# Experts: gate weights and third biases as exact parts in 20-row matmuls; one comparison for both one-hots

**Trace summary.** How to read it: one execution, slowest core, us unless ns; L and a number is a source line. 1 busy time by engine, 2 the same in 40 slices (tenths; PEclk the granted TensorE clock), 3 DMA queues, 4 the chain that set the end, 5 groups by cost and what they waited for, 6 DMA issues and landing times. The chain is left out here.

```text
span 1853.3 us, 35846 instructions
## 1 busy us (share of the span) xinstructions
PE 1632.6 (88%) x11947; PEld 1401.9 (76%) x11947; DVE 1074.3 (58%) x1931; ACT 1096.8 (59%) x2005; POOL 71.0 (4%) x93
## 2 busy tenths in 40 slices
PE   5777777599999999988999899999999999994496
PEld 5666666599999999985666699987777887773364
DVE  5599888489999999984454312223322122667611
ACT  1387777688888888873334456556665555652121
POOL 2000000000000000000000100000000000011312
PEclk9887788699999999998999899999999999997698
DMA  7325555164040304003000244445554444564200
GB/s 196 88 68 152 169 153 165 57 153 115 15 99 15 99 15 99 1 1 83 1 0 1 73 117 104 118 108 131 133 136 118 118 103 118 149 177 121 63 15 21
DMA packets 130997, 169.98 MB, mean 92 GB/s; under 512 B 13820, under 2 KB 122530, under 8 KB 130879
## 3 DMA queue, kind: packets, MB, share of 16 engines
q1 hardware_dynamic: 120096, 155.59, 32.0%
q0 software_dynamic: 6368, 9.36, 2.1%
q10 hardware_dynamic: 4414, 3.47, 0.8%
HBM read 114.57 MB, written 53.76 MB: 91 GB/s over the span
## 5 line engine op out<-in xcount | busy, mean ns | idle before, releaser
L1567 PE MATMUL ps_sets<-arena,kinds 125*125 125x195 bf16 x2500 | 448.9, 247 | 31.9 <-DVE kinds L1499 30.9
L1463 ACT ACTIVATE kinds<-ed_rows,es_mask 125x625 bf16<-125x625 f32 x500 | 365.2, 808 | 61.8 <-PE ps_sets L1573 31.4
L1573 PE MATMUL ps_sets<-arena,kinds 125*125 125x195 bf16 x2300 | 398.5, 249 | 0.0
L1567 PEld LDWEIGHTS ps_sets<-arena,kinds 125*125 125x125 bf16 x2500 | 343.7, 137 | 38.8 <-DVE kinds L1499 38.3
L2436 ACT ACTIVATE onewide<-ring 125x625 fp32r (+1 forms) x375 | 256.9, 721 | 194.1 <-PE oneps L2205 190.8
L1573 PEld LDWEIGHTS ps_sets<-arena,kinds 125*125 125x125 bf16 x2300 | 309.6, 135 | 0.0
L2205 PE MATMUL oneps<-oneparts_b,onewide 125*125 125x512 f32 x1250 | 293.0, 395 | 0.0
L2205 PEld LDWEIGHTS oneps<-oneparts_b,onewide 125*125 125x125 f32 x1250 | 231.2, 186 | 59.6 <-DVE onefull L2304 2.5
L1494 DVE TENSOR_TENSOR kinds<-kinds,blk 125x2500 bf16<-125x2500 bf16 x120 | 182.4, 1520 | 37.3 <-ACT kinds L1463 32.1
L811 PE MATMUL ps_hist<-X 128*125 128x125 bf16 x1250 | 125.1, 260 | 58.2 <-DVE X L727 55.6
L1499 DVE TENSOR_TENSOR kinds<-blk,kinds 125x2500 bf16<-125x2500 bf16 (+1 forms) x110 | 167.6, 1523 | 8.2
(11 more groups left out here) (371 smaller groups left out, 2084.1 us busy)
## 6 DMA issues: line engine op xcount, KB each, us to landing
ring<-counts SPq DMA_DIRECT2D x50, 683.6 KB
ring<-countsT SPq DMA_DIRECT2D x50, 683.6 KB
countsT<-tr SPq DMA_DIRECT2D x25, 683.6 KB
blk<-counts SPq DMA_DIRECT2D x20, 546.9 KB
counts<-blk SPq DMA_DIRECT2D x3, 3418.0 KB
counts<-blk_odd SPq DMA_DIRECT2D x2, 3418.0 KB
ed_rows<-ed_dram SPq DMA_DIRECT2D x16, 273.4 KB
ring<-counts SPq DMA_DIRECT2D x50, 79.3 KB
```

What stands on the lines that cost most here:

```text
L1463: a.activation(kinds[:, slots(m)[0] + s, 0, :], ed_b[:, h, :], ACT.Relu, scale=MASK_SCALE, bias=k.es_mask[:, t0 + s, h:h + 1]).then_inc(ma ...
L1567: t_.matmul(out[0], kind[0], z[0], start=(t == 0), stop=False)
L1573: last = t_.matmul(out[1], kind[1], z[1], start=False, stop=(t == T - 1))
```

**Timings so far.**

- median of 3 runs: 1852.38 us (1851.33 to 1854.41)
- profiled execution: 1855.03 us, its span 1853.3 us
- TensorE busy: 1632.6 us (88%)
- VectorE busy: 1074.3 us (58%)
- ScalarE busy: 1096.8 us (59%)
- GpSimd busy: 71.0 us (4%)
- count stage, 80 to 338 us: VectorE 234.2 of 258 us, TensorE 185.1, ScalarE 191.4, TensorE clock 0.80
- experts, 862 to 1037 us: TensorE 171.5 of 175 us, VectorE 75.1, ScalarE 61.8, TensorE clock 1.00
- first experts' batch: ScalarE waits 5.1 us for the bias DMAs before its first copy of gate logits

**Computes.**

```
x = x + gnn0(layernorm(x), src, dst)     # 4 heads, 3125 nodes, 103125 edges
x = x + ffn0(layernorm(x))               # the experts, touched
x = x + gnn1(layernorm(x), edges)        # two convolutions
x = x + ffn1(layernorm(x))               # half of the rows
return x

def ffn0(x):                             # 3125 rows x 256
    shared = relu(relu(x @ sW1 + sb1) @ sW2 + sb2) @ sW3 + sb3          # 256 -> 256 -> 128 -> 256
    all_out[e] = relu(relu(x @ eW1[e] + eb1[e]) @ eW2[e] + eb2[e]) @ eW3[e] + eb3[e]   # 4 experts, 128, 64
    gates = softmax(x @ gW + gb)
    topv, topi = top_k(gates, 2); topw = softmax(topv)
    return shared + sum(all_out[topi] * topw)
```

**Modification.** In the experts, each gate weight is split into its upper 12 bits of mantissa and the rest, and the third biases likewise, so that every product is exact in float32r. The gate matrix has 20 columns in place of 5: upper, rest, upper, rest (each with the constant 1 or 0 of the shared bias); the bias matrix has the matching 20 rows, of which GpSimd makes the parts. Both matmuls with the transposed gates run in float32r. The gate spread writes two banks of `ps_t`, where the transposed gates were, in place of the banks of `ps_f` that the second layer writes, and the waits follow. The biases of the gates and of the first layer are loaded by the SyncE queue, behind the experts' first weights, no longer by ScalarE's. In the count stage the two cuts lie in one buffer `cutG` and one comparison of 2500 elements a partition makes both one-hots; the iota that it reads is ten times repeated, filled once by GpSimd in the setup. A few buffers share memory. The cut diff leaves out the same edits in a phase that does not run and two buffer declarations.

```diff
...
                 g.drain().then_inc(consts, 1)
+                for gg in range(2 * U):
+                    g.tensor_copy(k.iota_rep[:, gg, :, :], k.iota_row[:, :].unsqueeze(2).to_broadcast([128, P, 2]))
+                g.drain()
...
     with scope(nc, k) as (sb, pb, sem):
-        iota_rep = sb("iota_rep", [128, U, P, 2], BF16)
-        hots = U * U * P * 2
-        row_hot, col_hot = (k.x_mem[:, :, :].rearrange("p t f -> p (t f)").bitcast(BF16)[:, c * hots:(c + 1) * hots]
-                            .rearrange("p (u g r c) -> p u g r c", u=U, g=U, c=2) for c in range(2))
+        hots = U * U * 2 * P * 2
+        hot = k.x_mem[:, :, :].rearrange("p t f -> p (t f)").bitcast(BF16)[:, 0:hots].rearrange("p (u g e r c) -> p u g e r c", u=U, g=U, e=2, c=2)
+        row_hot, col_hot = hot[:, :, :, 0, :, :], hot[:, :, :, 1, :, :]
         blk = [k.blk, sb("blk_odd", [P, T, QB], BF16)]
...
         zs = k.arena[:, :].bitcast(FP32).rearrange("p (t s) -> p t s", t=T)[:, :, 0:HEADS * D1]
-        full = sb("z_full", [P, HEADS, 2, D1], FP32)
-        rest = sb("z_rest", [P, HEADS, 2, D1], FP32)
+        full, rest = (k.num_mem[:, c * HEADS * 2 * D1:(c + 1) * HEADS * 2 * D1].rearrange("p (h e d) -> p h e d", h=HEADS, e=2) for c in range(2))
         ps = pb("ps_hist", [128, 3, 2, 512], FP32)
...
             def _(dve):
-                for gg in range(U):
-                    v.tensor_copy(iota_rep[:, gg, :, :], k.iota_row[:, :].unsqueeze(2).to_broadcast([128, P, 2]))
-                v.drain()
-
                 top_b = k.top[:, :].unsqueeze(1).to_broadcast([P, T, HEADS])
...
                             without_first(i)
-                        for cut, hot in ((k.rowG, row_hot), (k.colG, col_hot)):
-                            v.tensor_tensor(out=hot[:, u, :, :, :], in0=iota_rep[:, :, :, :],
-                                            in1=cut[:, bass.ds(i * U + u, 1), :, :].rearrange("q a g c -> q (a g) c").unsqueeze(2)
-                                            .to_broadcast([128, U, P, 2]), op=ALU.is_equal).then_inc(hot_done, 1)
+                        v.tensor_tensor(out=hot[:, u, :, :, :, :].rearrange("q g e r c -> q (g e) r c"), in0=k.iota_rep[:, :, :, :],
+                                        in1=k.cutG[:, bass.ds(i * U + u, 1), :, :, :].rearrange("q a g e c -> q (a g e) c").unsqueeze(2)
+                                        .to_broadcast([128, 2 * U, P, 2]), op=ALU.is_equal).then_inc(hot_done, 1)
...
-                    pe.wait_ge(hot_done, 2 * (U * i + u + 1))
+                    pe.wait_ge(hot_done, U * i + u + 1)
                     pe.wait_ge(blk_done, U * i + u + 1 - BACK[u] + U)
...
     FO = 2 * (1 + NB1 + PAIRS + 1)
+    E1 = EX + 1
+    GR = 4 * E1
     with scope(nc, k) as (sb, pb, sem):
...
         w3s = sb("moe_w3s", [128, F], FP32)
-        b3 = sb("moe_b3", [EX + 1, F], FP32)
+        b3 = sb("moe_b3", [GR, F], FP32)
+        b3_hi = sb("moe_b3_hi", [GR, F], FP32)
+        b3_lo = sb("moe_b3_lo", [GR, F], FP32)
+        b3_parts = sb("moe_b3_parts", [GR, F], FP32R)
+        is_hi = sb("moe_is_hi", [GR, 1], FP32)
+        is_lo = sb("moe_is_lo", [GR, 1], FP32)
         b1 = sb("moe_b1", [128, NB1], FP32)
...
         gb = sb("gate_b", [EX, 1], FP32)
-        pick = sb("moe_pick", [EX + 1, PAIRS, 128], FP32)
+        pick_hi = sb("moe_pick_hi", [GR, PAIRS, 128], FP32)
+        pick_lo = sb("moe_pick_lo", [GR, PAIRS, 128], FP32)
+        pick = sb("moe_pick", [GR, PAIRS, 128], FP32R)
         A1 = sb("moe_a1", [128, NB1, QB], FP32)
...
         g3 = sb("gate_s3", [P, U], FP32)
-        g5 = sb("gate_weights", [P, U, EX + 1], FP32)
-        gT = sb("gate_weightsT", [EX + 1, QB], FP32)
+        g5 = sb("gate_weights", [P, U, GR], FP32)
+        g5_parts = g5[:, :, :].rearrange("p u (a b e) -> p u a b e", a=2, b=2)
+        gT = sb("gate_weightsT", [GR, QB], FP32R)
         ps_t = pb("ps_tm", [128, 3, 512], FP32)
...
         cleared, first_in, bias_in, w_in = sem("m_cleared"), sem("m_first_in"), sem("m_bias_in"), sem("m_w_in")
+        b3_in, b3_top, b3_split = sem("m_b3_in"), sem("m_b3_top"), sem("m_b3_split")
         picks_done, stats_done, std_done = sem("m_picks"), sem("m_stats"), sem("m_std")
...
                     sp.dma_start(w1[:, q, 0:EX, :], w1e[q]).then_inc(first_in, 16)
+                sp.dma_start(gb[:, :], column(wr["L0_ffn_gb"])).then_inc(bias_in, 16)
+                for e in range(EX):
+                    sp.dma_start(b1[:, e:e + 1], column(wr["L0_ffn_eb1"][e])).then_inc(bias_in, 16)
+                for b in range(2):
+                    sp.dma_start(b1[:, EX + b:EX + b + 1], column(wr["L0_ffn_sb1"][b * 128:(b + 1) * 128])).then_inc(bias_in, 16)
                 for q in range(KF):
...
                 sp.dma_start(w3s[:, :], wr["L0_ffn_sW3"]).then_inc(w_in, 16)
-                sp.dma_start(b3[0:EX, :], wr["L0_ffn_eb3"]).then_inc(w_in, 16)
-                sp.dma_start(b3[EX:EX + 1, :], wr["L0_ffn_sb3"].rearrange("(a f) -> a f", a=1)).then_inc(w_in, 16)
+                for r in range(GR // E1):
+                    sp.dma_start(b3[r * E1:r * E1 + EX, :], wr["L0_ffn_eb3"]).then_inc(b3_in, 16)
+                    sp.dma_start(b3[r * E1 + EX:(r + 1) * E1, :], wr["L0_ffn_sb3"].rearrange("(a f) -> a f", a=1)).then_inc(b3_in, 16)
                 for s in range(RB):
...
-                g.memset(pick[:, :, :], 1.0)
+                for rows, first in ((pick_hi, 0), (pick_lo, E1)):
+                    g.memset(rows[:, :, :], 1.0)
+                    g.drain()
+                    g.affine_select(out=rows[:, :, :], in_=rows[:, :, :], compare_op=ALU.is_ge, fill=0.0, base=H2 * first,
+                                    pattern=[[128, PAIRS], [1, 128]], channel_multiplier=-H2)
+                    g.drain()
+                    g.affine_select(out=rows[:, :, :], in_=rows[:, :, :], compare_op=ALU.is_ge, fill=0.0, base=H2 - 1 - H2 * first,
+                                    pattern=[[-128, PAIRS], [-1, 128]], channel_multiplier=H2)
+                    g.drain()
+                g.tensor_tensor(out=pick[:, :, :], in0=pick_hi[:, :, :], in1=pick_lo[:, :, :], op=ALU.add)
+                g.drain().then_inc(picks_done, 1)
+
+                g.memset(is_hi[:, :], 1.0)
+                g.memset(is_lo[:, :], 1.0)
                 g.drain()
-                g.affine_select(out=pick[:, :, :], in_=pick[:, :, :], compare_op=ALU.is_ge, fill=0.0, base=0,
-                                pattern=[[128, PAIRS], [1, 128]], channel_multiplier=-H2)
+                g.affine_select(out=is_hi[:, :], in_=is_hi[:, :], compare_op=ALU.is_ge, fill=0.0, base=2 * E1 - 1,
+                                pattern=[[0, 1]], channel_multiplier=-1)
+                g.affine_select(out=is_lo[:, :], in_=is_lo[:, :], compare_op=ALU.is_ge, fill=0.0, base=-2 * E1,
+                                pattern=[[0, 1]], channel_multiplier=1)
+                pool.wait_ge(b3_top, 1)
+                g.tensor_tensor(out=b3_lo[:, :], in0=b3[:, :], in1=b3_hi[:, :], op=ALU.subtract)
                 g.drain()
-                g.affine_select(out=pick[:, :, :], in_=pick[:, :, :], compare_op=ALU.is_ge, fill=0.0, base=H2 - 1,
-                                pattern=[[-128, PAIRS], [-1, 128]], channel_multiplier=H2)
-                g.drain().then_inc(picks_done, 1)
+                g.tensor_scalar(b3_hi[:, :], b3_hi[:, :], is_hi[:, 0:1], None, ALU.mult)
+                g.tensor_scalar(b3_lo[:, :], b3_lo[:, :], is_lo[:, 0:1], None, ALU.mult)
+                g.drain()
+                g.tensor_tensor(out=b3_parts[:, :], in0=b3_hi[:, :], in1=b3_lo[:, :], op=ALU.add)
+                g.drain().then_inc(b3_split, 1)
                 clear_past(k, pool)
...
                 v.memset(k.pa[:, :, 2 * F:X2].bitcast(FP32), 1.0)
-                v.memset(g5[:, :, :], 1.0)
+                v.memset(g5_parts[:, :, :, 0, :], 1.0)
+                v.memset(g5_parts[:, :, :, 1, :], 0.0)
                 for e in range(EX):
...
                     v.drain()
-                    v.tensor_tensor(out=g5[:, :, 0:EX], in0=m1[:, :, :], in1=m2[:, :, :], op=ALU.add)
+                    v.tensor_tensor(out=lg[:, :, :], in0=m1[:, :, :], in1=m2[:, :, :], op=ALU.add)
+                    v.drain()
+                    for r in range(2):
+                        v.tensor_scalar(g5_parts[:, :, r, 0, 0:EX].bitcast(I32), lg[:, :, :].bitcast(I32), HI_MASK, None, ALU.bitwise_and)
+                    v.drain()
+                    for r in range(2):
+                        v.tensor_tensor(out=g5_parts[:, :, r, 1, 0:EX], in0=lg[:, :, :], in1=g5_parts[:, :, r, 0, 0:EX], op=ALU.subtract)
                     v.drain().then_inc(g_ready, 1)
...
                             dve.wait_ge(share_psum, 2 * PAIRS * i + 2 * c + j + 1)
-                            v.tensor_tensor(out=A2p[:, c, lo:lo + n], in0=ps_f[:, j, 0:n], in1=A2p[:, c, lo:lo + n], op=ALU.mult)
```

(49 more changed lines are left out.)

**Effect.** Faster: a run takes 1.2% less time than it did.

The changed kernel takes 1830.25 us (median of 4 runs, 1829.89 to 1832.69), the kernel before 1852.68 us beside it (4 runs). The ratio is 0.9881, 95% interval 0.9864 to 0.9898. The profiled execution's span fell by 24.5 us, from 1853.3 to 1828.8 us.

What follows compares the result with a forecast made beforehand. The prediction took VectorE to pace the count stage and TensorE the experts' stage. Its terms, 11 + 10.5 - 1 + 2 + 3 + 1 = 26.5 us of gain, gave 1826 us, range 1817 to 1839.

Steps and rivals of the forecast that it cites:

- The two matmul terms: Experts: shorter gate-spread matmuls, 11 us less over five batches; shorter output bias matmuls, 10.5 us less over 25 tiles.
- the iota copies: Count stage: the copies of the iota leave VectorE, 1 us less.
- the charge for the split: Experts' gate chain: splitting adds about 1.0 us, about covered; 0.2 us a batch charged, 1 us in all.
- the start of the experts: First batch: the gate bias lands earlier, so ScalarE's wait of 5.1 us shrinks, 2 us less.
- the merged comparison: Count stage: one comparison of 2500 elements takes about 1.52 us, nearly no gain per unit, 3 us over 125 units.
- The gate spread: Experts: about 0.15 us per half, VectorE wait gone; 2.2 us less per batch, 11 us over five.
- The third bias: Experts' outputs: bias matmul falls from 0.69 us to some 0.12 us; 0.42 us less per tile, 10.5 us over 25.
- The strongest way to slower: Count stage: merged comparison at 1.70 us, not 1.44, costs 33 us, giving 1859 us; chance of slower by over 0.2%: 0.05.

**Why the prediction was right in its outcome, and where its terms were off.**

The forecast was 1826 us, with 1817 to 1839 as the range and 26.5 us as the gain; measured were 1830.25 us and 22.4 us between the medians, 24.5 us between the two profiles.

**The main cause.** The kernel got faster because the experts' stage is paced by TensorE, and two small matmuls there, the spread of the gates over their experts' rows and the product of gates and third biases, became shorter, and the first stopped writing the bank that the second layer needs. Of 24.5 us between the profiles, 16.5 us fall between the first gate transposes and the first matmul of the convolutions. By the third batch's distances the gate spread went from 1.40 to 0.48 us, twice a batch (10 x 0.92 = 9.2 us), and the third-layer matmuls from 10.56 to 8.98 us (5 x 1.58 = 7.9 us), 17.1 us together. With both matmuls in float32 again and the spread in its old bank, and all else kept as changed, four batches took 153.5 us, as before the change (153.1 us), where the changed kernel takes 139.6 us, and the profiled span was 17.2 us longer. With only the passes longer again the kernel took 1844.6 us, with only the old banks 1836.0 us.

**The sum came closer than its terms.** The two matmul terms were 4.4 us too high together and the iota copies 2 us, the charge for the split was 1 us too much, and the start of the experts and the merged comparison were 3.2 us too low. These errors offset each other, so that the forecast is only 2.0 us above the 24.5 us of the profiles is in part luck.

**The gate spread, 11 us forecast, 9.2 us measured.** The mechanism was right, the size a little high: the term took 0.30 us for the two halves of a spread, and the next layer's matmul starts 0.48 us after the first of them; no run separates the loading of their weights from their passes. That the wait for VectorE would vanish was right: with the old banks and short passes it is still there, and a spread takes 1.01 us, 0.53 us more than the changed kernel's.

**The third bias, 10.5 us forecast, 7.9 us measured.** The term was mis-sized. It set a busy time (0.69 us for two records) against a pace of 0.12 us and counted 0.42 us a tile; the difference of the two is 0.57 us, and the forecast does not say how it came to 0.42. By starts, the bias matmul was 0.62 us ahead of the next one and is 0.30 us ahead: 0.32 us a tile. The pace of 0.12 us, read where such matmuls follow each other, did not hold between float32 ones. The Trainium skill, FP8 and Floating Point Precision, section TensorE Precision Notes, says that true float32 goes through the array in four passes, and that the reduced form cuts its inputs to a shorter mantissa. The traces agree in the direction (two records became one), but the matmul's place in the sequence got two times shorter and not four times.

**The split on the gate chain, 1 us charged, none on the path.** The two more steps on VectorE took 0.67 us and ended 0.55 us ahead of the transposes that need them. With the matmuls undone and the split kept, the steady batches took what they took before the change (114.90 and 114.89 us for three); only the stretch from the first to the second gate transposes was 0.35 us longer.

**The start of the experts, 2 us forecast, 3.4 us measured, for a reason of which half was missed.** The forecast put it on the earlier biases. With the biases alone back on ScalarE's queue only 1.3 us were lost, and no wait for the DMA came back. The other 2.1 us go with the order of the loads. In the changed kernel six small loads more stand ahead of SyncE's prefetch of counts, and in the kernel before, with the four loads of the second weights issued ahead of that prefetch and nothing else changed, the wait for the biases fell from 5.15 to 2.53 us and the gates came 2.3 us earlier. In the changed kernel itself this order was not undone. The Trainium skill, DMA: Bandwidth & Descriptors, section Queues, rings and completion order, says that each DMA engine takes turns between the queues that have work for it. These 5.15 and 2.53 us are in line with it, as small loads issued by ScalarE waited longer when SyncE's prefetch was issued sooner behind them, but no run here shows the turns themselves.

**The count stage, 3 us forecast for the merge, 4.8 us measured.** VectorE's comparisons do set the pace there, as forecast; the step that failed was the price of the merged comparison, put at 1.52 us (1.44 us with the overlap of 0.08 taken off) from the row of the attention's product. Listed by size, that row mixes 100 instructions of 2500 elements with 20 of 3125, and its median is 1.468 us against a mean of 1.520. The merged comparison takes 1.46 us, 1.375 us from start to start, where the pair took 1.44. With two comparisons put back alone the stage took 254.9 us in place of 250.1 us, though the launch moved by 2.0 us only. VectorE is busy with comparisons for 8.6 us less and waits 3.9 us more for ScalarE, which is now almost as late.

**The iota copies, 1 us forecast, given back.** VectorE no longer makes them (1.69 us), but the casts that write the cuts put both into one interleaved buffer and went from 1.64 to 2.94 us, a cost that the forecast left out. The stage started 1.0 us later in the changed profile. Part of that is the setup's first layernorm, in which VectorE waited 9.5 us for ScalarE against 8.3 us before, a wait that was between 6.5 and 10.7 us in runs with the same setup code.

The strongest way to slower, a merged comparison that streams worse than the pair, did not come: it streams a little better.

**What to carry to other kernels.**

Where an engine is busy almost without a break, price an instruction by the distance between starts, not by its busy time, and look at whether a group mixes sizes. A small matmul that goes into the bank which the next layer needs can cost twice, in its own passes and in the other engines' reading of the bank. Take both away together, since each hides a part of the other: here the banks alone were worth 0.35 us a batch, and 1.11 us once the passes were short. Issue small loads that someone is waiting for ahead of a large prefetch, on whichever queue that is.

**What the runs showed of the hardware.**

- A float32 matmul with 20 rows of weights takes the same time as one with 5: 1.40 us for a spread and 2.11 us for a tile in both.
- A float32r matmul of 256 columns between float32 ones is followed by the next after 0.30 us, where in a run of float32r matmuls in the convolutions the starts are 0.12 us apart (1100.05, 1100.17, 1100.30 us in the trace before).
- VectorE's casts of the same 1250 elements took 1.64 us into a buffer of one cut and 2.94 us into the one in which both cuts alternate in pairs.
- ScalarE's wait for small bias loads was 2.6 us longer (5.15 for 2.53 us) when another queue began to issue a 2.3 MB prefetch 0.2 us after the issue of the last two biases had begun, and not 2.1 us after it.
